# Rotary turn on VectorE, gate norm in the output weight, and half of the expert products behind the loop

## The diff under test

The expert jobs of the last four token tiles leave the loop; they run in a loop of their own (`later`) behind the chain's transposes, with two weight tiles in turn, while VectorE computes the softplus. The rotary turn goes from GpSimd to VectorE, as one product of 1,024 columns with cosine and sine side by side and one sum of 512, between the path scan and the steps of the next pair. The gate norm's weight is no longer multiplied into the gate: ScalarE multiplies it into each group's output weight `wo` in the attention. The jobs are spread over the pairs as 1 and 2 in turn.

```diff
-    JOBS = 10 * ["qk"] + 2 * ["v"] + TT * ["gate"] + TT * ["expert"]
+    LATER = 4
+    JOBS = 10 * ["qk"] + 2 * ["v"] + TT * ["gate"] + (TT - LATER) * ["expert"]
...
+    def turn_qk(self, dve, i, u):
+
+        a, swapped = (self.out[:, u % self.SLOTS, n, :] for n in range(2))
+        dve.wait_ge(self.copied, i * self.n + u + 1 + self.SLOTS)
+        dve.tensor_tensor(self.out[:, u % self.SLOTS], self.out[:, u % self.SLOTS], self.turn[:], ALU.mult)
+        dve.drain()
+        dve.tensor_tensor(a, a, swapped, ALU.add).then_inc(self.turned, 1)
+
+    def add_expert(self, k, pool, i, u):
+
+        t = self.jobs[u][1]
+        pool.wait_ge(self.copied, i * self.n + u + 1 + self.SLOTS)
+        pool.tensor_tensor(k.G[:, t, :], k.G[:, t, :], self.out[:, u % self.SLOTS, 0, :], ALU.add).then_inc(self.summed, 1)
+
+    def later(self):
+
+        return [(j, e, TT - self.LATER + e) for j in range(2) for e in range(self.LATER)]
+
+    def later_product(self, k, pe, i, j, e, t):
+
+        if e == 0:
+            pe.wait_ge(self.later_in[j], 16 * i + 16)
+        pe.wait_ge(self.copied, KV0 * self.n + (2 * i + j) * self.LATER + e + 1)
+        for c in range(C):
+            last = pe.matmul(k.ps[:, e, :], k.XT[:, c, t * P:(t + 1) * P], self.w["eg"[j]][:, c, :], start=(c == 0), stop=(c == C - 1))
+        last.then_inc(self.projected, 1)
+
+    def later_copy(self, k, act, i, j, e, t):
+
+        n = (2 * i + j) * self.LATER + e
+        act.wait_ge(self.projected, KV0 * self.n + n + 1)
+        act.wait_ge(self.summed, KV0 * (TT - self.LATER) + n + 1)
+        act.activation(self.out[:, e, 0, :], k.ps[:, e, :], ACT.Copy, scale=k.route[:, t, ds(2 * i + j, 1)]).then_inc(self.copied, 1)
+        if e == self.LATER - 1:
+            self.later_load(k, act, 2 * i + j + 2, j)
...
     def finish_gate(self, k, act):
 
-        act.wait_ge(self.finished, KV0 * self.n + self.SLOTS)
+        for j in range(2):
+            act.wait_ge(self.later_in[j], 16 * (KV0 // 2 + 1))
+        act.wait_ge(self.summed, (KV0 + 1) * (TT - self.LATER) + KV0 * self.LATER)
         for t in range(0, TT, 2):
             act.activation(k.G[:, t:t + 2, :], k.G[:, t:t + 2, :], ACT.Silu)
-
-    def on_pool(self, k, pool, i, u):
...
-        if kind == "qk":
-            pool.tensor_tensor(a, a, self.cos[:], ALU.mult)
-            pool.tensor_tensor(swapped, swapped, self.sin[:], ALU.mult)
-            pool.drain()
-            pool.tensor_tensor(a, a, swapped, ALU.add).then_inc(self.finished, 1)
-        elif kind == "gate":
-            a3 = a.rearrange("p (h e) -> p h e", h=QG)
-            pool.tensor_tensor(a3, a3, fan(self.gn[:], [P, QG, HD], 1), ALU.mult).then_inc(self.finished, 1)
-        elif kind == "expert":
-            pool.tensor_tensor(k.G[:, x, :], k.G[:, x, :], a, ALU.add).then_inc(self.finished, 1)
...
+        plan = [[list(itertools.islice(jobs, n)) for n in (1, p % 2)] for p in range(PAIRS)]
...
                     for p in range(PAIRS):
                         chain.find_path(dve, i, p)
+                        for u in sum(plan[p - 1], []) if p else []:
+                            if ahead.jobs[u][0] == "qk":
+                                ahead.turn_qk(dve, i, u)
+                        chain.steps(dve, i, p)
                         if p:
                             chain.chain(dve, i, p - 1)
...
                 pe.wait_ge(chain.z_ready, 1)
                 for s in range(2):
-                    last = pe.transpose(k.ps[:, 0, s * P:(s + 1) * P], chain.z[:, s].rearrange("p n h -> p (n h)"), k.ident[:])
+                    last = pe.transpose(k.ps[:, 4, s * P:(s + 1) * P], chain.z[:, s].rearrange("p n h -> p (n h)"), k.ident[:])
                 last.then_inc(chain.z_ready, 1)
+                with pe.Fori(0, KV0 // 2) as i:
+                    for j, e, t in ahead.later():
+                        ahead.later_product(k, pe, i, j, e, t)
                 pe.wait_ge(dt_ready, 1)
...
                     for s, m, g, slot, b in steps(i):
+                        if b == 0:
+                            act.wait_ge(w_in[slot], 16 * i + 16)
+                            act.activation(wo[:, slot], wo[:, slot], ACT.Copy, scale=gn[:, 0:1]).then_inc(w_scaled[slot], 1)
                         for n in range(TB):
```

More of the change, by code:

```diff
@@ L602, in allocate @@
         self.out = st.sb("ahead", [P, self.SLOTS, 2, L])
[L603 to L607, removed]
+        self.turn = st.sb("turn", [P, 2, L])
+        self.tab_in, self.projected, self.copied, self.turned, self.summed = st.sems(
+            "tables_in", "projected", "projection_copied", "qk_turned", "expert_summed")
+        self.later_in = st.sems("later_weights_in0", "later_weights_in1")
         self.w_in = {kind: st.sem(f"{kind}_weights_in") for kind in self.WEIGHT}
         self.stored = st.sems(*(f"projection_stored{s}" for s in range(self.SLOTS)))
-        st.start_at_one(*[self.copied] * self.SLOTS, *[self.finished] * self.SLOTS, *self.stored)
+        st.start_at_one(*[self.copied] * self.SLOTS, *[self.summed] * (TT - self.LATER), *self.stored)
     def tables(self, k, sp):
-        sp.dma_start(self.cos[:], k.ins["rope_cos"]).then_inc(self.tab_in, 16)
-        sp.dma_start(self.sin[:], k.ins["rope_sin"]).then_inc(self.tab_in, 16)
-        sp.dma_start(self.gn[:], k.ins["a0_gn"].partition_broadcast(P)).then_inc(self.tab_in, 16)
+        sp.dma_start(self.turn[:, 0, :], k.ins["rope_cos"]).then_inc(self.tab_in, 16)
+        sp.dma_start(self.turn[:, 1, :], k.ins["rope_sin"]).then_inc(self.tab_in, 16)
     def load(self, k, eng, kind, i):
@@ L629, in store @@
                "gate": lambda: self.gate[ds(i, 1), b, :, x, :]}[kind]()
-        sp.wait_ge(self.finished, i * self.n + u + 1 + self.SLOTS)
+        if kind == "qk":
+            sp.wait_ge(self.turned, i * 10 + u + 1)
+        else:
+            sp.wait_ge(self.copied, i * self.n + u + 1 + self.SLOTS)
         sp.dma_start(dst.rearrange("g p f -> p (g f)"), self.out[:, s, 0, :]).then_inc(self.stored[s], 16)
@@ L664, in copy @@
         act.wait_ge(self.projected, n + 1)
-        act.wait_ge(self.finished, n + 1)
         if self.kept[u - self.SLOTS]:
             act.wait_ge(self.stored[s], 16 * (stores[s] * i + self.stores_before(u)) + 1)
+        else:
+            act.wait_ge(self.summed, (TT - self.LATER) * i + u + 1)
         if kind == "qk":
@@ new lines, in later_copy, with later_load @@
+    def later_copy(self, k, act, i, j, e, t):
[5 more added lines that the diff above has]
+            self.later_load(k, act, 2 * i + j + 2, j)
+    def later_load(self, k, act, x, j):
+        act.dma_start(self.w["eg"[j]][:], k.ins["moe_w"][ds(x, 1)].rearrange("g p c f -> p (g c) f")).then_inc(self.later_in[j], 16)
@@ L681, in finish_gate, with later_add @@
+    def later_add(self, k, pool, i, j, e, t):
+        n = (2 * i + j) * self.LATER + e
+        pool.wait_ge(self.copied, KV0 * self.n + n + 1 + self.SLOTS)
+        pool.tensor_tensor(k.G[:, t, :], k.G[:, t, :], self.out[:, e, 0, :], ALU.add).then_inc(self.summed, 1)
     def finish_gate(self, k, act):
-        act.wait_ge(self.finished, KV0 * self.n + self.SLOTS)
+        for j in range(2):
+            act.wait_ge(self.later_in[j], 16 * (KV0 // 2 + 1))
+        act.wait_ge(self.summed, (KV0 + 1) * (TT - self.LATER) + KV0 * self.LATER)
@@ L684, in finish_gate @@
         for t in range(0, TT, 2):
             act.activation(k.G[:, t:t + 2, :], k.G[:, t:t + 2, :], ACT.Silu)
-    def on_pool(self, k, pool, i, u):
-        kind, x, b = self.jobs[u]
-        a, swapped = (self.out[:, u % self.SLOTS, n, :] for n in range(2))
-        if kind == "v":
-            pool.drain()
-        pool.wait_ge(self.copied, i * self.n + u + 1 + self.SLOTS)
-        if kind == "qk":
-            pool.tensor_tensor(a, a, self.cos[:], ALU.mult)
-            pool.tensor_tensor(swapped, swapped, self.sin[:], ALU.mult)
-            pool.drain()
-            pool.tensor_tensor(a, a, swapped, ALU.add).then_inc(self.finished, 1)
-        elif kind == "gate":
-            a3 = a.rearrange("p (h e) -> p h e", h=QG)
-            pool.tensor_tensor(a3, a3, fan(self.gn[:], [P, QG, HD], 1), ALU.mult).then_inc(self.finished, 1)
-        elif kind == "expert":
-            pool.tensor_tensor(k.G[:, x, :], k.G[:, x, :], a, ALU.add).then_inc(self.finished, 1)
-        else:
-            pool.nop().then_inc(self.finished, 1)
@@ L836, in find_path, with steps @@
         last.then_inc(self.path_ready, 1)
+    def steps(self, dve, i, p):
+        m = i * PAIRS + p
         dve.drain()
@@ L885, in step_sizes @@
         ahead.allocate(st)
[L887 to L901, removed]
+        jobs = iter(range(ahead.n))
+        plan = [[list(itertools.islice(jobs, n)) for n in (1, p % 2)] for p in range(PAIRS)]
         def softplus(do):
@@ L994, in _ @@
                 pool.drain()
-                pool.wait_ge(ahead.tab_in, 48)
                 pool.wait_ge(chain.x_split, 1)
@@ L998, in _ @@
```

(76 more changed lines are left out.)

## The computation

```python
def _L0_ffn_ref(x, gate_w, expert_w):
    ...
    out = jnp.einsum('bsh,eho,bse->bso', x, expert_w, w_e)
# layer 0, main branch: q, k, v, gate = projections of x; q and k get a rotary turn;
# the step sizes are a softplus of x @ Win.T + dt_bias; then
        y = y / rms * gnorm_w
        gate = (hidden_states @ Wg.T).reshape(B, L, H, D)
        y = y * (gate * jax.nn.sigmoid(gate))
        return y.reshape(B, L, H * D) @ Wo.T
x = x + s * g     # g = silu of the experts' sum
```

## Baseline

| what | us |
|---|---|
| median of 3 runs (4262.38 to 4267.6) | 4263.04 |
| the profiled execution, its own time | 4277.44 |
| its span in the trace | 4275.7 |
| TensorE busy / VectorE / ScalarE / GpSimd over the span | 3632.3 / 2505.6 / 1410.3 / 1043.7 |
| chain scan (VectorE, 256), mean | 2.239 |
| path scan (VectorE, 256), mean; in stretches where GpSimd rests, a pair of them | 1.536; 2.34 |
| GpSimd, q and k: cos product / sin product / sum (80 each), mean | 2.097 / 2.289 / 2.122 |
| GpSimd: gate norm / expert addition (64 each), mean | 1.762 / 1.641 |

### Its profile

The page is one execution under the profiler, slowest core; times in us unless marked ns, Lnnn a source line. Parts: engine busy times, 40 slices in busy tenths (PEclk is TensorE's granted clock), DMA queues, the critical chain, the costliest instruction groups (busy, mean ns, idle before and its releaser), DMA issues. The chain is left out here.

```text
span 4275.7 us, 45704 instructions
## 1 busy us (share of the span) xinstructions
PE 3632.3 (85%) x14418; PEld 2100.4 (49%) x14418; DVE 2505.6 (59%) x3421; ACT 1410.3 (33%) x2742; POOL 1043.7 (24%) x668
## 2 busy tenths in 40 slices
PE   0799999999999992599996888867986988888887
PEld 0466565666656561355554454533433434555553
DVE  7688797888879887577773444442002001455552
ACT  0356455554645551233331111111100101344441
POOL 0547374563736540323220100000000000000000
PEclk9999999999999996799997999987998999766768
DMA  0111111111111010333320110100110110000001
GB/s 20 59 57 58 38 60 36 64 43 42 63 36 60 36 62 10 126 142 129 140 96 18 74 38 36 49 14 5 44 47 10 34 37 30 1 0 0 0 0 39
DMA packets 59214, 197.86 MB, mean 46 GB/s; under 512 B 7681, under 2 KB 8322, under 8 KB 47266
## 3 DMA queue, kind: packets, MB, share of 16 engines
q1 hardware_dynamic: 52562, 162.66, 10.2%
q10 hardware_dynamic: 6480, 33.03, 2.1%
HBM read 151.50 MB, written 44.17 MB: 46 GB/s over the span
## 5 line engine op out<-in xcount | busy, mean ns | idle before, releaser
L847 DVE TENSOR_TENSOR_SCAN S<-dt_arena 128x768 f32<-128x768 f32 x256 | 563.0, 2239 | 107.3 <-ACT dt_arena L815 107.1
L834 DVE TENSOR_TENSOR_SCAN dt_path<-dt_y,dt_floor 128x512 f32<-128x512 f32 x256 | 382.7, 1536 | 85.8 <-ACT dt_y L805 83.7
L815 ACT ACTIVATE dt_arena<-ps 128x256 f32<-128x256 f32 x512 | 201.1, 517 | 303.7 <-PE ps L795 303.7
L839 DVE TENSOR_TENSOR S<-dt_path 128x1024 f32<-128x1024 f32 x128 | 237.6, 1856 | 11.8
L1179 PE MATMUL ps<-gla_wo,gla_yT 128*128 128x512 f32 x544 | 240.7, 596 | 0.7 <-ACT gla_yT L1304 0.7
L789 PE MATMUL ps<-S,dt_minus 128*128 128x512 f32 x512 | 240.6, 592 | 0.0
L780 PE MATMUL ps<-dt_dh,dt_xh 128*128 128x256 f32 x512 | 185.6, 363 | 56.7 <-issue 31.3
L654 PE MATMUL ps<-dt_wg,XT 128*128 128x512 f32 x512 | 230.0, 592 | 0.0
L645 PE MATMUL ps<-XT,dt_wq 128*128 128x512 f32 x512 | 230.0, 592 | 0.0
L654 PE MATMUL ps<-dt_we,XT 128*128 128x512 f32 x512 | 230.0, 592 | 0.0
L795 PE MATMUL ps<-dt_dh,dt_xh 128*128 128x256 f32 x512 | 195.8, 382 | 0.0
(11 more groups left out here) (377 smaller groups left out, 7526.7 us busy)
## 6 DMA issues: line engine op xcount, KB each, us to landing
ahead_qk<-dt_ahead SPq DMA_DIRECT2D x80, 256.0 KB, 2.0
gla_qkT<-ahead_qk SPq DMA_DIRECT2D x16, 1280.0 KB, 6.2
ahead_gate<-dt_ahead SPq DMA_DIRECT2D x64, 256.0 KB, 2.2
gla_dec<-gla_g_dram SPq DMA_DIRECT2D x16, 1024.0 KB, 8.3
gla_sg<-ahead_gate SPq DMA_DIRECT2D x16, 1024.0 KB, 10.6
pair_w<-in_a_wqkv SPq DMA_DIRECT2D x8, 1536.0 KB, 6.3
dt_wq<-in_a_wq ACTq DMA_DIRECT2D x9, 1024.0 KB, 5.3
dt_wg<-in_a_wg ACTq DMA_DIRECT2D x9, 1024.0 KB, 4.8
```

Source lines behind the costliest of these rows:

```text
L815: last = act.activation(to[:, h].rearrange("p (c i) -> p c i", c=C), rest[:, h, :, :, n], ACT.Copy, scale=-1.0)
L834: last = dve.tensor_tensor_scan(self.path[:, h, 1:], self.y[:, h, :], self.floor[:, 0:1].to_broadcast([P, D]), 0.0, ALU.subtract, ALU.subt ...
L839: dve.tensor_tensor(self.d[:, p % 2], self.path[:, :, 1:], self.path[:, :, 0:D], ALU.add).then_inc(self.step_ready, 1)
L847: dve.tensor_tensor_scan(self.track[:, h, :], self.first[:, p % 2, h], self.second[:, p % 2, h], 0.0, ALU.add, ALU.subtract)
```

## Expected

The prediction took TensorE to bound the chain loop. From 4263 us it took 92 for the loop, added 22 for the softplus and 1 for scaling Wo: 4194 us, range 4166 to 4224.

## On the chip

The edit saved 2.6% of the run time.

The changed kernel takes 4149.45 us (median of 4 runs, 4147.83 to 4153.42), the kernel before 4262.71 us in the same set of runs: ratio 0.9735, 95% interval 0.9719 to 0.9752. The profiled executions took 4277.44 us before and 4148.87 us after; the first is 15 us above its kernel's median, so the spans differ by 129 us, more than the medians (113 us).

What follows compares the result with a forecast made beforehand.

Steps and rivals of the forecast that it cites:

- TensorE sets the pace of the loop, VectorE does not: Chain loop: in a stretch as long as an iteration TensorE is busy 174.4 of 179 us, VectorE 152.6.
- the loop's gain: Chain loop: moved expert jobs save at most 100 us, less 1 us per iteration for VectorE: -92 us.
- The stretch of 179 us: Chain loop before the change: a profiled stretch taken as long as one iteration, TensorE busy 174.4 us of it.
- The price of a moved job: Chain loop: one expert job holds TensorE for 3.12 us; eight iterations lose at most 8 x 4 x 3.12 = 100 us.
- VectorE becomes co-limiting in seven of 16 pairs, 1 us per iteration: Chain loop: VectorE needs 10.5 us a pair with the turn, TensorE 10.4; 1 us per iteration comes off the gain.
- Moved jobs fill the softplus and cost 22 us: Behind the loop: TensorE's 110 us of moved jobs and VectorE slowed by GpSimd's additions end near together: +22 us.
- Scaling Wo costs 1 us: Attention: eight added ScalarE passes of 2 us fall behind the previous step's normalisation: +1 us.
- The way to slower: Chain loop: turn and sum delay TensorE's rest products 6 us in seven pairs per iteration: +336 us, about 4530; slower 0.04.

## Looking back

### Why the prediction was wrong, and where it was right

**The main cause of the gain: 32 expert jobs left the loop that TensorE bounds, and with them the loop body became short enough to stay loaded.** With TensorE's body padded by 96 empty instructions, so that it is loaded anew in each turn as before, moving the jobs brought the end of the loop forward by 107.8 us; without padding it came another 35.7 us earlier, 143.5 in all. The softplus behind the loop gave 29.3 us back. That makes -114 us; the medians show -113. Part of the gain hangs on the rotary turn: with it put back on GpSimd the loop ended at 1548.08 instead of 1490.00 us, 58 us of the 143.5 lost.

**"TensorE sets the pace of the loop, VectorE does not": right.** With the rotary turn on VectorE and the norm in Wo, but all experts in the loop, the loop ended at 1633.53 us, before the change at 1633.51.

**The step that failed: the loop's gain was taken as the moved jobs alone, 100 us less 8 for VectorE.** Measured it is 143.5 us, 51.5 more: 35.7 from the reload that is gone, 7.8 from the jobs' price (107.8 instead of 100), and the 8 taken off for VectorE, whose wait the 35.7 already contain. Only the work that left was counted, but the old loop also stood still where it turned. At one turn TensorE waited 4.4 us for nothing that the profile names, and then ran at a granted clock of 0.57 to 0.61 for some 8 us; an instruction queue moved nine packets per turn. In the changed kernel the wait is 0.7 us, the clock 1.00 and the packets are gone. 96 empty instructions in TensorE's body brought all of it back, and 35.7 us, while a half iteration away from the turn kept its 77.28 us (77.29). So it is the length of the body and not the work in it. The wait could have been seen beforehand, in the old kernel's list of waits from 300 to 1500 us (us in total, times, longest), at the products that open an iteration:

```profile
PE ps L780 <- issue: 30.8, 13, 4.4
```

The stretch of 179 us that the prediction took for an iteration holds one such wait: 4.1 of its 4.6 us without work. (An iteration takes 184.3 us.) The prediction left the wait in as a cost that stays.

The Trainium skill bears on this: "Runtime: NRT & Kernel Launch", section "Instruction fetch mechanics", says that an engine's instructions come through a FIFO in blocks of 16 KiB or 256 instructions, that TensorE's holds 2048 instructions, and that a taken branch whose target is not in the current two-page window makes the engine wait for a DMA. The traces agree on the block (1.15 MB in 70 packets is 16.4 KB each) and on the wait behind a branch. They differ on the window: the changed kernel's body of 1567 listed instructions, over six blocks, went round without a packet at any turn. Whether 2048 is the limit they can't say: bodies of 1635 and 1663 listed instructions were loaded anew in each turn, 1591 in two of seven. But by the page's figure the nine packets of a turn would hold 2304 instructions, an estimate that is above each of these lists, so it stays open how the list compares with what is loaded.

**The price of a moved job was too low: 3.12 us, measured 3.37 (107.8 / 32).** I took the time from the job's first weight load to the first one behind it. But behind a job the first weight load of the next products is followed by its successor after 0.43 us, while among those products the loads are 0.12 us apart: the job's last pass still holds the engine. The spacing of its eight weight loads, 8 x 0.43 = 3.4 us, which I used for the moved jobs behind the loop, was the price inside it too.

**"VectorE becomes co-limiting in seven of 16 pairs, 1 us per iteration": the size right, the place wrong.** TensorE waits for VectorE's steps 5.2 us in six iterations, 0.9 each. But it does so at one place, some 11 us behind the turn of the loop, and in no other pair. One such wait, VectorE's chain scans before it and GpSimd's product beside them:

```profile
663.88 1.98 PE L820 MATMUL ps<-S,dt_minus 128*128 128x512 f32 x4 [0.72 <-DVE S L874]
653.81 5.47 DVE L882 TENSOR_TENSOR_SCAN S<-dt_arena 128x768 f32<-128x768 f32 x2 [2.51 <-ACT dt_arena L846]
654.32 3.35 POOL L798 TENSOR_TENSOR dt_dl<-dt_signed,dt_w 128x1024 fp32r<-128x1024 f32 x1
```

The scans took 5.47 instead of 3.40 us and began late, behind a wait of 2.51 us for ScalarE. That the forecast 1 us came out was luck.

**What the rotary turn gave: half seen.** Beside GpSimd VectorE's step addition took 2.07 us in the kernel before, without it 1.22. The prediction used this only to price VectorE's load. With the turn back on GpSimd, and all else changed, the kernel took 4210.51 us: TensorE then waits for VectorE 37.9 us in about six iterations instead of 5.2, and the loop ends 58 us later. So the turn on VectorE is worth 58 us in the shortened loop, and in the old one, together with the norm in Wo, nothing. The moved jobs let TensorE go faster; the moved turn lets VectorE follow.

**"Moved jobs fill the softplus and cost 22 us": right in kind, 29.3 measured.** Two ends were forecast near each other, TensorE's and VectorE's; VectorE's was the later. TensorE's last moved job ended at 1602.2 us, VectorE gave the step sizes at 1610.6. The same 204 operations kept VectorE busy for 78.1 us there before the change and for 107.3 us after it, so the whole 29.3 us are VectorE's operations taking longer. Each of GpSimd's 32 additions holds it up by 29.3 / 32 = 0.92 us, against 0.85 priced; with 32 x 0.85 = 27 the prediction had the better number in hand and took 22. Two such meetings in the changed kernel, VectorE's lines, with an undisturbed one between them:

```profile
1496.78 1.50 DVE L523 TENSOR_TENSOR dt_arena<-dt_arena 128x257 f32<-128x257 f32 x1
...
1498.73 0.43 DVE L523 TENSOR_TENSOR dt_arena<-dt_arena 128x257 f32<-128x257 f32 x1
...
1500.47 1.20 DVE L206 TENSOR_SCALAR dt_arena<-dt_arena 128x257 uint32<-128x257 uint32 x1
```

and GpSimd's beside them:

```profile
1496.74 1.26 POOL L728 TENSOR_TENSOR G<-G,dt_ahead 128x512 f32<-128x512 f32 x1 [13.97 <-ACT dt_ahead L716]
1500.17 1.35 POOL L728 TENSOR_TENSOR G<-G,dt_ahead 128x512 f32<-128x512 f32 x1 [2.17 <-ACT dt_ahead L716]
```

VectorE's operation lasts until GpSimd's is through (1.50 instead of 0.43 us; the one with a single input 1.20 instead of 0.30). The Trainium skill, "GPSIMD Engine Reference", section "Specifications", has the two engines share the interfaces to the SBUF, with contention for VectorE instructions with two SBUF inputs or in a 2-port perf mode; for two inputs this trace agrees, and in which mode the operation with one input ran it doesn't show.

**"Scaling Wo costs 1 us": too small to be shown.** From the store of g to the start of the attention's last addition it is 547.2 us before and 548.7 after. But with all experts back in the loop and Wo scaled all the same it is 545.5, less than before, and in the other kernels that scale Wo 545.9 to 549.1.

**The way to slower** (the turn holds back TensorE's rest products by 6 us a pair, 336 us) did not come; TensorE waits for VectorE's steps 0.9 us per iteration.

### What to carry to other kernels

Look at the place where a loop turns, not only at the mean over an iteration: a wait on "issue" there, a lower clock behind it and packets in an instruction queue in every iteration say that the body is loaded anew, and fewer instructions (here 68) can take that away. Test it by padding, which leaves the work alone. A part of a change that is worth nothing alone can be worth much beside another (here the rotary turn, worth nothing in the old loop and 58 us in the shortened one): when the work of the engine that bounds the loop gets shorter, look at once at the engine that comes next.

### What the runs showed that was not expected

The limit is not sharp. With 24 empty instructions more, 1591 listed, TensorE's body was loaded anew in two of seven turns within one run; each time nine packets came and the iteration took 170.2 or 171.0 instead of 166.3 us. Part of the price of a reload is the clock: in the kernel with 96 empty instructions a gap of 3.9 us was followed by 3.4 us at a granted clock of 0.50, the lower of its two levels (1.2 of 2.4 GHz).
